# Building and transposing the distance operands of eight batches at once, two batches per row tile, in a fused graph-layer kernel

## The edit

Eight batches at once.

U holds the rows of all eight batches, two batches in each tile of 32 rows, and is built by one call of `rows` for a group, behind the group's last message; the call in the GRU stage is gone. Four transposes turn them, behind conv2's first product and the turn of the last chunk; the four in the GRU stage and the four behind `third` are gone. ScalarE copies the right operand once and the left operand twice, each time scaled by a column of ones and zeros that leaves only the rows of its batch (`EVEN`), so a distance product runs over 32 rows, of which 16 are zero on the left. The first distances of a group stand behind conv2's second product (in the first group behind its fourth), and the exponentials of the first four batches stand behind `late_hi(g, 3)`. Some calls around them change places on ScalarE and VectorE.

```diff
--- before.py
+++ after.py
...
-        U = sb("U", [P, 2, MB, 4, 32], F32R)
-
-        LR = sb("LR", [P, 2, N], F32R)
+        U = sb("U", [P, 2, MB, GB, KIND], F32R)
...
         idn4 = bias_rows[:, 0:P]
-        S = sb("S", [P, Q, MB, 4, 4])
-        sq3, sq, sqn = sb("sq3", [P, MB * 4, 3]), sb("sq", [P, MB * 4, 1]), sb("sqn", [P, MB * 4, 1])
...
-        lr_bank = [bank[6], bank[5]]
+        lr_bank = bank[5]
...
@@ -431,21 +431,22 @@
                 pe.wait_ge(msg_ready, 5)
                 spread(msg_first_bank[4], MW, True).then_inc(bias_spread, 1)
 
-            def turn_rows(g, q, first=False):
-
-                pe.wait_ge(rows_ready, 2 * g + q + 1)
-                if first and q == 0:
-                    pe.wait_ge(msg_ready, 6)
-                out = (lr_first_bank if first else lr_bank)[q]
+            def turn_rows(g, first=False):
+
+                pe.wait_ge(rows_ready, g + 1)
+                if first:
+                    pe.wait_ge(msg_ready, 8)
+                else:
+                    pe.wait_ge(hn_ready, 4 * g)
                 for i in range(2):
                     for mb in range(MB):
-                        last = nc.tensor.transpose(out[:, i * N + mb * P:i * N + (mb + 1) * P],
+                        last = nc.tensor.transpose(lr_bank[:, i * N + mb * P:i * N + (mb + 1) * P],
                                                    f32(U[:, i, mb]).rearrange("p b k -> p (b k)"), idn[:, :])
                 last.then_inc(lr_done, 1)
 
             def distances(g, q, first=False):
 
-                pe.wait_ge(lr_ready, 2 * g + q + 1)
+                pe.wait_ge(lr_ready, g + 1)
                 if q == 1:
                     pe.wait_ge(exp_ready, 8 * g + 4)
                 elif first:
@@ -453,8 +454,8 @@
                     pe.wait_ge(bias_kept, 1)
                 for mb in range(MB):
                     for i in range(4):
-                        rows = slice(32 * i, 32 * i + KIND)
-                        last = mm(dist_bank[i][:, mb * N:(mb + 1) * N], LR[rows, 0, mb * P:(mb + 1) * P],
+                        rows = slice(32 * i, 32 * i + 2 * KIND)
+                        last = mm(dist_bank[i][:, mb * N:(mb + 1) * N], LR[rows, 2 * q, mb * P:(mb + 1) * P],
                                   LR[rows, 1, :], start=True, stop=True)
                         if mb == MB - 1:
                             last.then_inc(dist_done, 1)
@@ -465,7 +466,7 @@
                 pe.wait_ge(a_ready, 8 * g + b + 1)
                 if b == 0:
                     if first:
-                        pe.wait_ge(lr_ready, 2)
+                        pe.wait_ge(msg_ready, 8)
                     else:
                         pe.wait_ge(y_ready, 4 * g)
                 elif b % 2 == 0:
@@ -552,12 +553,11 @@
                         messages(0, b, True)
                 elif n == 1:
                     keep_bias()
+                elif n == 2:
                     pe.wait_ge(idn_loaded, 16)
-                    turn_rows(0, 0, True)
-                elif n == 2:
+                    turn_rows(0, True)
+                elif n == 3:
                     distances(0, 0, True)
-                elif n == 3:
-                    turn_rows(0, 1, True)
                 elif n == 4:
                     distances(0, 1)
                     gather(0, 0, True)
@@ -579,16 +579,17 @@
                         first_between(n)
                     elif n == 0:
                         turn(g - 1, NC - 1, False)
+                        turn_rows(g)
+                    elif n == 1:
                         pe.wait_ge(z_ready, 4 * g)
                         pe.wait_ge(hn_ready, 4 * g)
                         pe.wait_ge(narg_ready, 4 * g)
                         distances(g, 0)
                     elif n == 2:
-                        pe.wait_ge(exp_ready, 8 * g + 4)
+                        pe.wait_ge(exp_ready, 8 * g + 2)
                         pe.wait_ge(vb_ready, 4 * g)
                         third(g, 0)
                         third(g, 1)
-                        turn_rows(g, 1)
                     elif n == 3:
                         gather(g, 0, first)
                         gather(g, 1, first)
@@ -620,9 +621,6 @@
                 if k >= 1:
                     pe.wait_ge(z_ready, 4 * g + k)
                 part(z_bank, HHZ, xk, start=True).then_inc(gx_done, 1)
-                if k == NC - 1 and not last:
-                    pe.wait_ge(y_ready, 4 * g + 2)
-                    turn_rows(g + 1, 0)
                 if k == 0:
                     pe.wait_ge(m_ready, 4 * g + 1)
                 part(r_bank, IMR, mk)
@@ -649,9 +647,7 @@
             def turn(g, k, last):
 
                 pe.wait_ge(f_ready, 4 * g + k + 1)
-                if k == 2 and not last:
-                    pe.wait_ge(lr_ready, 2 * g + 3)
-                elif k in (1, 2):
+                if k in (1, 2):
                     pe.wait_ge(y_ready, 4 * g + k)
                 elif k == NC - 1 and not last:
                     pe.wait_ge(msg_ready, 8 * g + 15)
@@ -766,7 +762,7 @@
                 act.wait_ge(msg_done, 8 * g + b + 1)
                 out = both_blocks(msg_first_bank[b] if first else msg_bank[b % 2])
                 nc.scalar.activation(msg[:, b], out[:, :, 0:P], ACT.Relu)
-                nc.scalar.activation(S[:, b // 4, :, b % 4, :], out[:, :, P:MW], ACT.Copy).then_inc(msg_ready, 1)
+                nc.scalar.activation(S[:, :, b % 4, b // 4, :], out[:, :, P:MW], ACT.Copy).then_inc(msg_ready, 1)
 
             def set_bias(g, b):
 
@@ -781,14 +777,14 @@
                 act.wait_ge(bias_spread, 1)
                 nc.scalar.activation(bias_rows[:, :], msg_first_bank[4][:, 0:MW], ACT.Copy).then_inc(bias_kept, 1)
 
-            def operands(g, q, first=False):
-
-                act.wait_ge(lr_done, 2 * g + q + 1)
-                if q == 1:
-                    act.wait_ge(dist_done, 8 * g + 4)
-                src = (lr_first_bank if first else lr_bank)[q]
-                nc.scalar.activation(LR[:, :, :], src[:, :].rearrange("p (i n) -> p i n", i=2),
-                                     ACT.Copy).then_inc(lr_ready, 1)
+            def operands(g):
+
+                act.wait_ge(lr_done, g + 1)
+                nc.scalar.activation(LR[:, 1, :], lr_bank[:, N:], ACT.Copy)
+                for q in range(Q):
+                    last = nc.scalar.activation(LR[:, 2 * q, :], lr_bank[:, 0:N], ACT.Copy,
+                                                scale=cst[:, EVEN + q:EVEN + q + 1])
+                last.then_inc(lr_ready, 1)
 
             def weights(g, b):
                 act.wait_ge(dist_done, 8 * g + b + 1)
@@ -881,23 +877,20 @@
                     nc.scalar.activation(w_hi[:, 1, :], w_hhr, ACT.Copy).then_inc(whi_ready, 1)
                     half(g, 0, first)
                     keep_bias()
-                    operands(0, 0, True)
                     slot_high(F0, F_one, slot_diff, 1)
                     tap_hi(0)
                     sum_hi(3)
                     act.wait_ge(tsum_ready, 1)
                     nc.scalar.activation(tw_hi[:, 0:2 * NTE, :], tapsum3, ACT.Copy).then_inc(twhi_ready, 1)
...
+                    operands(0)
...
                     half(g, 1, first)
                     act.wait_ge(hhr_ready, 1)
-                    weights(g, 0)
-                    weights(g, 1)
                     tap_hi(1)
                     slot_high(E3, E_all[:, 3], ehigh_ready, 1)
-                    weights(g, 2)
                     shared(g, 1, 0)
                     shared(g, 1, 1)
-                    weights(g, 3)
-                    operands(g, 1, True)
+                    for b in range(4):
+                        weights(g, b)
                     slot_high(F1, F_one, slot_diff, 2)
                     tap_hi(2)
                     tap_hi(3)
@@ -925,17 +918,17 @@
                     sums_hi(g, 3)
                     return
                 shared(g, 0, 0)
+                operands(g)
                 late_hi(g, 2)
...
                 shared(g, 0, 1)
+                late_hi(g, 3)
                 weights(g, 0)
                 weights(g, 1)
-                late_hi(g, 3)
                 weights(g, 2)
                 weights(g, 3)
                 half(g, 0, first)
                 late_hi_f(g, 2)
                 pre(g, 0)
-                operands(g, 1)
                 half(g, 1, first)
                 late_hi_f(g, 3)
                 shared(g, 1, 0)
@@ -977,8 +970,6 @@
                         if k == 0:
                             set_bias(g + 1, 0)
                         set_bias(g + 1, 2 * k + 1)
-                        if k == NC - 1:
-                            operands(g + 1, 0)
                     act.wait_ge(rhn_done, 4 * g + k + 1)
...
@@ -1337,17 +1328,17 @@
                 odd = hn[:, 0, side * (CH // 2):(side + 1) * (CH // 2)].rearrange("p (x o b) -> p x o b", o=1, b=2)
```

(58 more changed lines are left out.)

## The program it belongs to

```python
# x [32, 256, 128], mask [32, 256, 256] (0 or 1), d = 128, all float32
xc = transpose(x, (0, 2, 1))
h = relu(bn(conv1d(xc, conv1_w, 0)))                    # 1 tap
h = bn(conv1d(h, conv2_w, 8))                           # 17 taps
x_conv = transpose(relu(h + xc), (0, 2, 1))
s = x @ w_se.T + b_se                                   # 3 columns
sq = sum(s * s, -1)
dist = sq[:, :, None] + sq[:, None, :] - 2.0 * einsum('bnd,bmd->bnm', s, s)
A = exp(-dist) * mask
msg = relu(x @ w_msg.T + b_msg)
x_nmp = einsum('bnm,bmd->bnd', A, msg)
x_in = concatenate([x_conv, x_nmp], -1)
gi = x_in @ w_ih.T + b_ih
gh = x @ w_hh.T + b_hh
r, z = sigmoid(gi_r + gh_r), sigmoid(gi_z + gh_z)
n = tanh(gi_n + r * gh_n)
x = layernorm(x + (1 - z) * n + z * x)
```

## Where the time went without the edit

| | |
|---|---|
| median of 3 runs | 295.37 us (294.95 to 296.41) |
| the profiled execution: time, span | 295.08 us, 292.8 us |
| TensorE matmuls (PE) busy | 284.1 us, 97% of the span, 1500 instructions |
| TensorE weight loads (PEld) busy | 236.7 us, 81% |
| VectorE (DVE) busy | 246.6 us, 84% |
| ScalarE (ACT) busy | 202.9 us, 69% |
| GpSimd (POOL) busy | 45.8 us, 16% |
| chain that ended last | PE 63%, DVE 25%, issue 5%, ACT 4% |

### Its profile

One profiled execution on the slowest core, in us unless ns is written; L12 is line 12 of the kernel. 1 busy time (PEld: TensorE's weight loads), 2 busy tenths in 40 slices (PEclk: granted clock), 3 DMA queues, 4 the chain that ended last, 5 costly groups with the idle time before them and its releaser, 6 DMA issues.

```text
span 292.8 us, 5034 instructions
## 1 busy us (share of the span) xinstructions
PE 284.1 (97%) x1500; PEld 236.7 (81%) x1500; DVE 246.6 (84%) x690; ACT 202.9 (69%) x464; POOL 45.8 (16%) x79
## 2 busy tenths in 40 slices
PE   8999999999999999999999999999999999999991
PEld 5787788788887878988888888988888798888881
DVE  2799899979999989659999997749999997935795
ACT  2988656598884769478874869568885767725454
POOL 3000004201102070002201252001100334000113
PEclk9999999999999999999999999999999999999998
DMA  7602441451113122732213041542201041340003
GB/s 240 236 0 75 144 160 57 118 215 48 53 37 110 72 73 108 196 129 72 72 36 107 2 142 72 184 175 72 72 30 41 0 143 72 85 130 0 13 25 107
DMA packets 12256, 27.23 MB, mean 93 GB/s; under 512 B 1362, under 2 KB 2132, under 8 KB 12116
## 3 DMA queue, kind: packets, MB, share of 16 engines
q1 hardware_dynamic: 11956, 26.03, 26.7%
q10 hardware_dynamic: 288, 1.05, 1.1%
HBM read 22.88 MB, written 4.19 MB: 92 GB/s over the span
## 4 chain that ended last, share of the span: by engine, by line
PE 63%; DVE 25%; issue 5%; ACT 4%; DMA 1%; POOL 1%; DVEq 0%; SPq 0%; POOLq 0%
PE bank L389 61%; DMA x<-xt_dram 1%; DVE EF L1299 1%; DVE c_lo L1394 1%; DVE EF L1313 1%; PE bank L659 1%; PE bank L442 1%; DVE ec_lo L1269 1%; DVE H L1382 1%; DVE V_lo L1318 1%; ACT hn L998 1%; DVE cw_lo L1219 1%; DVE first L1409 1%; ACT H L762 1%; DVE x_lo L1248 1%
## 5 line engine op out<-in xcount | busy, mean ns | idle before, releaser
L389 PE MATMUL bank<-x_hi,w_hl 128*128 128x512 f32 (+1 forms) x122 | 44.5, 405 | 0.0
L389 PE MATMUL bank<-c_hi,w_hl 128*128 128x512 f32 (+1 forms) x98 | 35.6, 390 | 0.0
L389 PE MATMUL bank<-m_hi,w_hl 128*128 128x512 f32 (+1 forms) x74 | 27.6, 392 | 0.0
L1135 POOL TENSOR_TENSOR EF<-EF 128x132 f32<-128x132 f32 x12 | 6.5, 542 | 134.1 <-DVE EF L1308 134.1
L389 PEld LDWEIGHTS bank<-x_hi,w_hl 128*128 128x128 f32 x122 | 22.9, 188 | 5.0 <-DVE x_lo L1248 0.5
L873 ACT ACTIVATE xn<-xn,first 128x128 f32<-128x128 f32 x48 | 19.1, 484 | 7.7 <-DVE first L1429 7.7
L389 PE MATMUL bank<-T_hi,cw_hi 128*128 128x256 f32 (+1 forms) x71 | 23.7, 334 | 0.0
L389 PE MATMUL bank<-x_lo,w_hl 128*128 128x512 f32 (+1 forms) x61 | 23.7, 388 | 0.0
L389 PE MATMUL bank<-ec_hi,cw_hi 128*128 128x512 f32 x56 | 22.9, 409 | 0.1
L389 PEld LDWEIGHTS bank<-c_hi,w_hl 128*128 128x128 f32 x98 | 18.4, 188 | 4.5 <-DVE m_lo L1376 0.5
L389 PE MATMUL bank<-ec_hi,cw_lo 128*128 128x512 f32 x56 | 22.0, 393 | 0.0
(11 more groups left out here) (183 smaller groups left out, 832.1 us busy)
## 6 DMA issues: line engine op xcount, KB each, us to landing
adj<-adj_dram SPq DMA_DIRECT2D x16, 512.0 KB, 5.0
x<-xt_dram SPq DMA_DIRECT2D x16, 256.0 KB, 3.3
xn<-xn_dram SPq DMA_DIRECT2D x16, 256.0 KB, 4.9
out_dram<-xn SPq DMA_DIRECT2D x15, 256.0 KB, 2.1
xr<-xt_dram SPq DMA_DIRECT2D x12, 256.0 KB, 3.7
xn<-wcv_dram SPq DMA_DIRECT2D x1, 1024.0 KB, 7.6
xr<-xt_dram ACTq DMA_DIRECT2D x1, 768.0 KB, 6.3
EF<-wsm_dram SPq DMA_DIRECT2D x1, 512.0 KB, 3.2
```

The source lines that it names most:

```text
L389: return nc.tensor.matmul(out, lhs, rhs, start=start, stop=stop, skip_group_check=True)
L1135: nc.gpsimd.tensor_tensor(next_diff(k), even[:, :, 2:], odd[:, :, 0:HQ - 2], ALU.subtract).then_inc(odd_step, 1)
```

## Expected

TensorE, busy for 284.1 of 292.8 us, was taken to set the time. From 295.4 us, less 2.4 for transposes, less 0.6 for removed waits, plus 0.6 for new waits: 293.0 us, range 291.6 to 294.7.

## Measured

Change in run time: +0.61%.

The changed kernel takes 297.12 us (median of six runs, 296.90 to 297.52) against 295.22 us for the kernel before in the same six rounds: a ratio of 1.0061, 95% interval [1.0043, 1.0079]. The span of the profiled execution is 294.8 us, 2.0 us longer.

A forecast was written before the change was run, and what follows sets the result against it.

The forecast's parts named there:

- Halving the transposes takes 2.4 us off: Row transposes on TensorE: 16 instead of 32, at 0.15 us each, so 2.4 us go.
- 32 rows of weights cost what 16 do: The 64 distance products on TensorE: 32 rows of weights instead of 16 should cost TensorE nothing.
- Two small terms at each change of group: TensorE at three changes of group: 0.6 us of new waits, against 0.6 us of waits for T_lo removed.
- Both engines have slack there: VectorE and ScalarE: merged row building and three operand copies replace two smaller sets, and both engines have slack for it.
- the order behind conv2's second product is all that may give time back: Later exponentials, then read and copy before conv2's fourth product: about 0.2 us new wait in each of three group changes.
- The strongest way to a slower kernel: ScalarE's exponentials, read and copy 1.3 us late at three group changes: 3.9 us lost against 2.4 gained, 296.9 us.

## Looking back

### Why the prediction was wrong

The prediction was 293.0 us, faster; the kernel took 297.12 us, slower than the 295.22 us before. The main cause: TensorE stood waiting in two places that the prediction had not followed, 2.0 us in the first group (1.5 and 0.5 us) and 1.6 us in the three later groups together, by the view of its waits. The change puts the first distances, and with them exponentials and masks, later, and moves calls on VectorE; two orders elsewhere in the programs, which the diff does not touch, turned that into these waits. With one load moved in SyncE's program and one exponential moved in ScalarE's, the changed kernel took 293.11 us.

- **Halving the transposes takes 2.4 us off: right as busy time, too large as time.** Their group fell from 4.8 us (32) to 2.4 us (16). But the end of a set of four overlaps the next product, and by the starts of the matmuls a set delays the stream by about 0.45 us, which makes an estimate of 1.8 us for the four sets that are gone. With both waits removed the changed kernel is 1.9 us faster than the kernel before with the same two moves (293.11 against 295.03 us), and that holds all that the change does.
- **32 rows of weights cost what 16 do: right.** The 64 distance products took 4.1 us in both kernels, 328 ns each. The Trainium skill ("TensorE: Matmul & The Clock Gate", section "Why this matters for your kernels") has a single product of 32 rows take as long as one of 128. This trace agrees as far as it goes, from 16 to 32 rows; no run here has more rows in these products.
- **Two small terms at each change of group, both right.** The waits for a low part (T_lo) in front of the first pair of thirds, the parts of conv2 that TensorE computes into the PSUM banks of the distances, were to go: they were 0.6 us in three, and none is left. A new wait of 0.2 us in front of conv2's fourth product was to come: in the last change of group that product starts at 237.83 us, about 0.2 us later than the matmuls ahead of it would have let it.
- **"Both engines have slack there", and that the order behind conv2's second product is all that may give time back: this is the step that failed.** It followed the later exponentials only to the next product on TensorE, and took VectorE (84% busy) and ScalarE (69%) as engines that can be late without harm. It did not follow the masks and the moved calls to what stands behind them in each in-order program. The runs showed what that cost: one moved call gave back 2.1 us for the first group, another 2.4 us for the later ones, and both together 4.0 us, at places for which the prediction had put nothing.
- **The first group: the order of the loads in SyncE's program.** SyncE waits for the second mask on VectorE before it loads the third pair of masks, and two chunks of x stand behind that load. The masks came 1.5 us later, so x was issued late (32.62 us against 31.11 us), VectorE waited 2.24 us for it instead of 0.99 us, and TensorE stood 1.5 us in front of the third gather and 0.5 us for a later low part. With all of x loaded ahead of that mask load, and the masks themselves still late, the first wait was gone, the second was 0.2 us, and the time was 295.06 us, 2.1 us less.
- **Groups 1 to 3: eight normalisations ahead of an exponential.** The change moved the low part of the first pair sum on VectorE ahead of the shifts of the normalisation. ScalarE's 3.2 us of normalisations started later with the shifts, and the exponential behind them, which empties a PSUM bank for the second pair of thirds, came too late for TensorE: from conv2's sixth product to those thirds it took about 2.3 us instead of 1.6 us in each of the three groups. With that exponential ahead of the normalisations the stretch was back at 1.6 us and the kernel took 294.70 us, 2.4 us less. With the pair sum alone put back behind the shifts these waits were gone too, but 0.3 us in each group appeared in front of the third gather. The Trainium skill ("PSUM — Partial Sum Buffer", section "Engine vs sequencer instructions") states that the queues of ScalarE, VectorE and GpSimd are strictly first in, first out. This trace agrees: the exponential started at 112.13 us behind the normalisations, and at 109.03 us when it stood ahead of them.
- **The strongest way to a slower kernel** was given as 296.9 us by a late chain of exponentials, read and copy, 1.3 us in each change of group. The time came out close to it, but not by that way: that chain cost 0.2 us in each. In the same way it is luck that the kernel with both moves took 293.11 us, close to the 293.0 us of the prediction: it contains two moves that the prediction knew nothing of.

What is open: the two moves are better orders than those of before, since x then no longer waits until masks are applied; so the 4.0 us they give measure the waits of the changed kernel, and do not divide the 1.9 us between causes. In the later groups the pair sum explains 0.7 of the 1.8 us by which the shifts came later in group 1; the rest is hardly more than the 1.0 us by which TensorE's own stream was late there, but what the later masks add on VectorE was not tested by itself.

### What to carry to other kernels

Where one engine is busy for 97% of the span, a change that moves another engine's work later must be followed through every program that waits on it, to the end of the stage, the DMA issues among them: an order that had just been early enough is where it bites. When the busy engine has less to do and the kernel is slower, the view of its waits names the new waits, and the timeline of the engine named there shows which unrelated work stands ahead of what is awaited. Here moving one call at each of the two places was enough to get the gain. And work taken off a pipelined engine is counted by the starts of what follows it, not by its busy time: 0.45 us against 0.60 us for a set of four transposes here.

### What the runs showed of the hardware

The row building with twice as many elements in each instruction took 1.66 us (89.66 to 91.32 us) for eight batches, where one set for four batches had taken 1.45 us (224.93 to 226.38 us): at these sizes (8 to 96 elements a partition) twice the elements cost 0.21 us more, so most of the time goes with the number of instructions. ScalarE's copy of 128x256 out of PSUM took 384 ns plain and 472 ns with a column of scales (medians), so the three copies of a group in the changed kernel add up to 1.33 us, where the two of 128x512 that they replace took 598 ns each, 1.20 us; TensorE waited for neither.
